# Attention probabilities: normalised into fp16 halves from PSUM and transposed by DMA, with two score banks

**Profile.** One profiled execution on the slowest core, in us unless ns is written; L12 is line 12 of the kernel. 1 busy time (PEld: TensorE's weight loads), 2 busy tenths in 40 slices (PEclk: granted clock), 3 DMA queues, 4 the chain that ended last, 5 costly groups with the idle time before them and its releaser, 6 DMA issues.

```text
span 2674.6 us, 47958 instructions
## 1 busy us (share of the span) xinstructions
PE 2334.5 (87%) x16200; PEld 1378.6 (52%) x16200; DVE 2483.1 (93%) x4173; ACT 1611.3 (60%) x2922; POOL 885.0 (33%) x847
## 2 busy tenths in 40 slices
PE   5899998988989888999988989898899889899854
PEld 2455555555555555555555555555555555555532
DVE  4779999999999999999999999999998999999997
ACT  5557665566666556666556666556666556666630
POOL 2203243333233333233333324333323333323343
PEclk9899999999999999999999999999999999999986
DMA  6000001000010000000000010000000000000000
GB/s 220 17 33 17 33 33 34 25 10 33 32 34 33 26 18 24 34 33 34 32 18 17 33 34 33 34 24 9 33 33 34 33 25 9 32 32 17 17 16 16
DMA packets 46362, 83.60 MB, mean 31 GB/s; under 512 B 9184, under 2 KB 9184, under 8 KB 45536
## 3 DMA queue, kind: packets, MB, share of 16 engines
q1 hardware_dynamic: 43440, 71.36, 7.8%
q10 hardware_dynamic: 2608, 8.39, 0.8%
HBM read 62.96 MB, written 16.78 MB: 30 GB/s over the span
## 4 chain that ended last, share of the span: by engine, by line
DVE 58%; issue 19%; PE 18%; ACT 2%; DVEq 1%; DMA 0%; SPq 0%; POOL 0%; ACTq 0%; POOLq 0%
DVE nmax L972 8%; DVE amaxc L1103 7%; DVE late L1090 6%; DVE pT_l L990 4%; DVE late L1094 4%; PE gen L579 4%; DVE kv L1008 4%; DVE late L1083 4%; PE gen L383 3%; PE gen L384 3%; PE gen L385 3%; DVE late L1075 2%; PE gen L570 2%; DVE kvT_l L1002 2%; DVE late L1025 2%
## 5 line engine op out<-in xcount | busy, mean ns | idle before, releaser
L1328 POOL TENSOR_SCALAR late<-late,cw,cb 128x256 f32<-128x256 f32 x512 | 447.6, 882 | 728.0 <-DVE late L1083 645.3
L714 ACT ACTIVATE probs<-sim_ps,nbias 128x512 f32<-128x512 f32 x512 | 346.8, 683 | 272.3 <-DVE nbias L976 271.9
L1346 POOL TENSOR_TENSOR late<-late,sc 128x1024 f32<-128x1024 f32 x126 | 313.3, 2510 | 583.4 <-ACT sc L786 583.4
L720 ACT ACTIVATE probs<-probs,rinv 128x512 f32<-128x512 f32 x512 | 340.9, 718 | 47.1 <-DVE rinv L983 47.1
L730 ACT ACTIVATE pT_h<-pT_ps 128x1024 f16<-128x1024 f32 x256 | 260.7, 1018 | 129.0 <-PE pT_ps L448 121.7
L448 PE MATMUL pT_ps<-identf,probs 128*128 128x128 f32 x2048 | 277.3, 279 | 55.8 <-DVE pT_l L990 53.5
L972 DVE TENSOR_REDUCE nmax<-sim_ps 128x2 f32<-128x1024 f32 x256 | 310.2, 1212 | 12.6 <-PE sim_ps L436 12.6
L570 PE MATMUL gen<-xqT,wT 128*128 128x256 bf16 x2048 | 271.3, 277 | 55.5 <-DVE kv L1008 49.2
L990 DVE SCALAR_TENSOR_TENSOR pT_l<-pT_ps,pT_h 128x1024 f16<-128x1024 f32 x256 | 310.8, 1214 | 3.8 <-ACT pT_h L730 3.4
L448 PEld LDWEIGHTS pT_ps<-identf,probs 128*128 128x128 f32 x2048 | 222.7, 141 | 132.5 <-issue 110.3
L1090 DVE SCALAR_TENSOR_TENSOR late<-late,cw 128x256 f32<-128x256 f32 x512 | 228.2, 486 | 36.4 <-issue 26.8
(11 more groups left out here) (125 smaller groups left out, 4660.7 us busy)
## 6 DMA issues: line engine op xcount, KB each, us to landing
cin<-in_ctx SPq DMA_DIRECT2D x32, 512.0 KB, 3.3
xin<-in_x SPq DMA_DIRECT2D x32, 512.0 KB, 3.8
late<-in_x SPq DMA_DIRECT2D x32, 512.0 KB, 3.5
out<-late SPq DMA_DIRECT2D x64, 256.0 KB, 2.1
late<-in_L_ffn_w ACTq DMA_DIRECT2D x1, 4096.0 KB, 17.7
wT<-in_L_xattn_Wkv SPq DMA_DIRECT2D x1, 2048.0 KB, 12.0
late<-in_L_ffn_w ACTq DMA_DIRECT2D x1, 2048.0 KB, 8.7
wT<-in_L_ffn_w ACTq DMA_DIRECT2D x1, 2048.0 KB, 8.1
```

Source lines behind the costliest of these rows:

```text
L714: nc.scalar.activation(probs[:, s % 2, h, :], sim_ps[:, h, :], ACT.Exp, bias=nbias[:, s % 2, h:h + 1], scale=SIM_SC, accum_out=psums[:, s ...
L720: nc.scalar.activation(probs[:, s % 2, h, :], probs[:, s % 2, h, :], ACT.Copy, scale=rinv[:, s % 2, h:h + 1]) \
L1328: nc.gpsimd.tensor_scalar(y[:, c, :], u[:, j % 4, c % 2, 1:S + 1], cw[:, c, 1:2], cb[:, c:c + 1], ALU.mult, ALU.add) \
```

**Old kernel.**

| what | value |
|---|---|
| time, median of 2 runs | 2686.62 us (2684.65 to 2688.6) |
| span of the profiled execution | 2674.6 us |
| VectorE (DVE) busy | 2483.1 us (93%) |
| TensorE (PE) busy | 2334.5 us (87%) |
| ScalarE (ACT) busy | 1611.3 us (60%) |
| GpSimd (POOL) busy | 885.0 us (33%) |
| chain that ended last, share of DVE, issue, PE | 58%, 19%, 18% |
| moved by DMA | 83.60 MB, mean 31 GB/s |

**Reference program.**

```python
def attention(x, latents, ...):             # x: context, latents: layernorm(x)
    xn, ln = layernorm(x, gm, bm), layernorm(latents, gl, bl)
    q = ln @ Wq
    k, v = split(concatenate([xn, ln], axis=-2) @ Wkv)
    q = q / scale                           # 8 heads, scale = 64 ** -0.5
    sim = einsum('bhid,bhjd->bhij', q, k)
    attn = softmax(sim - max(sim))
    out = einsum('bhij,bhjd->bhid', attn, v)
    return out @ Wout

def ffn(x, w1, conv_w, conv_b, w2):
    h = bit_linear(x, w1)                   # 8-bit activations, ternary weights, 512 -> 2048
    h = silu(depthwise_conv1d(h, conv_w, conv_b))
    return bit_linear(h, w2)                # 2048 -> 512

x = x + tanh(g_xattn) * attention(ctx, layernorm(x), ...)
x = x + tanh(g_ffn) * ffn(layernorm(x), ...)
```

**Patch.** ScalarE writes the exponentials back into PSUM, where the scores were, and normalises from there into a high fp16 half in SBUF, with the inverse sum multiplied by 4096. VectorE subtracts this half from the normalised PSUM values and writes the low half. One DMA per unit, issued by the SP queue, transposes both halves (128 x 2048 fp16) into the place from which the product with `v` reads them; the eight TensorE transposes of each unit and the two PSUM banks for them go. The scores get two pairs of banks, and the scores of a unit wait until the low half of the unit two before it is written. The sums get a scaling of their own ahead of the reciprocal, and the places of several instructions in the lists of ScalarE and VectorE change.

```diff
--- before.py
+++ after.py
...
-        probs = sb("probs", [P, 2, 2, 2 * S])
+        probs = sb("probs", [P, 2, 2, 2, 2 * S], F16)
...
-        pT_h, pT_l = sb("pT_h", [P, 2, KT, S], F16), sb("pT_l", [P, 2, KT, S], F16)
+        pT = sb("pT", [P, 2, 2, KT, S], F16)
...
-        sim_ps = pb("sim_ps", [P, 2, 512])
-        pT_ps = pb("pT_ps", [P, 2, KT, P])
+        sim_ps = pb("sim_ps", [P, 2, 2, 512])
         pv_ps = pb("pv_ps", [P, 512])
...
+            def transpose_probs(t, s):
+                lag, unit = finished_unit(t, s)
+                b, qt = t - lag, unit % TT
+                sp.wait_ge(sig.p_lo, 2 * (UNITS * b + unit + 1))
+                sp.sem_inc(sig.passed, 1)
+                if due(PAIRS * b + unit // TT):
+                    sp.wait_ge(sig.pv_psum, PAIRS * b + unit // TT)
+                    sp.sem_inc(sig.passed, 1)
+                sp.dma_start_transpose(pT[:, :, :, :, qt * P:(qt + 1) * P].rearrange("p l h k n -> p (l h k) n"),
+                                       probs[:, unit % 2, :, :, :].rearrange("p l h n -> p (l h n)")).then_inc(sig.pT1_landed if unit % 2 else sig.pT0_landed, 16)
+
             def iteration(t, par):
+                b, c = live(t, 1), live(t, 2)
+                if c:
+                    transpose_probs(t, 0)
...
                     sp.dma_start(cin[:, :, :], row(ctx_in, t + 1)).then_inc(sig.ctx_loaded, 16)
+                if b:
+                    transpose_probs(t, 1)
...
                     sp.dma_start(xin[:, :, :], row(x, t + 1)).then_inc(sig.x_loaded, 16)
+                if b:
+                    for s in range(2, UNITS):
+                        transpose_probs(t, s)
...
-                if due(2 * (UNITS * b + s)):
-                    pe.wait_ge(sig.exp_done, 2 * (UNITS * b + s))
+                if due(2 * (UNITS * b + s - 1)):
+                    pe.wait_ge(sig.p_lo, 2 * (UNITS * b + s - 1))
                 for i, (qq, kk) in enumerate(((q_h, k_h), (q_h, k_l), (q_l, k_h))):
                     for h in range(2):
                         r = slice(DH * h, DH * h + DH)
-                        mm = nc.tensor.matmul(sim_ps[:, h, :], qq[k][r, pair, qt * P:(qt + 1) * P], kk[k][r, pair, :],
+                        mm = nc.tensor.matmul(sim_ps[:, s % 2, h, :], qq[k][r, pair, qt * P:(qt + 1) * P], kk[k][r, pair, :],
                                               start=(i == 0), stop=(i == 2))
                 mm.then_inc(sig.sim_psum, 1)
-            def transpose_probs(t, s, par):
-                lag, unit = finished_unit(t, s)
-                n = UNITS * (t - lag) + unit
-                pe.wait_ge(sig.p_normed, 2 * (n + 1))
-                if due(n):
-                    pe.wait_ge(sig.pT_lo, n)
-                for h in range(2):
-                    for kt in range(KT):
-                        mm = nc.tensor.transpose(pT_ps[:, h, kt, :], probs[:, unit % 2, h, kt * P:(kt + 1) * P], identf[:, :])
-                mm.then_inc(sig.pT_psum, 1)
 
             def pv(t, s, par):
                 lag, pair = finished_pair(s)
                 b, k = t - lag, (par + lag) % 2
                 if pair == 0:
                     pe.wait_ge(sig.v_lo, KT * (b + 1))
-                pe.wait_ge(sig.pT_lo, UNITS * b + TT * (pair + 1))
+                pe.wait_ge(sig.pT0_landed, 16 * (PAIRS * b + pair + 1))
+                pe.wait_ge(sig.pT1_landed, 16 * (PAIRS * b + pair + 1))
                 if due(PAIRS * b + pair):
                     pe.wait_ge(sig.oT_lo, PAIRS * b + pair)
                 for kt in range(KT):
-                    for i, (vv, pp) in enumerate(((v_h, pT_h), (v_l, pT_h), (v_h, pT_l))):
+                    for i, (vv, part) in enumerate(((v_h, 0), (v_l, 0), (v_h, 1))):
                         for h in range(2):
                             c = (2 * pair + h) * DH
-                            mm = nc.tensor.matmul(pv_ps[DH * h:DH * h + DH, 0:S], vv[k][:, kt, c:c + DH], pp[:, h, kt, :],
+                            mm = nc.tensor.matmul(pv_ps[DH * h:DH * h + DH, 0:S], vv[k][:, kt, c:c + DH], pT[:, part, h, kt, :],
                                                   start=(kt == 0 and i == 0), stop=(kt == KT - 1 and i == 2))
                 mm.then_inc(sig.pv_psum, 1)
...
             def exp(t, s):
                 n = UNITS * (t - 1) + s
                 act.wait_ge(sig.nbias_ready, n + 1)
-                if due(n - 1):
-                    act.wait_ge(sig.pT_psum, n - 1)
                 for h in range(2):
-                    nc.scalar.activation(probs[:, s % 2, h, :], sim_ps[:, h, :], ACT.Exp, bias=nbias[:, s % 2, h:h + 1], scale=SIM_SC,
+                    nc.scalar.activation(sim_ps[:, s % 2, h, :], sim_ps[:, s % 2, h, :], ACT.Exp, bias=nbias[:, s % 2, h:h + 1], scale=SIM_SC,
                                          accum_out=psums[:, s % 2, h:h + 1]).then_inc(sig.exp_done, 1)
 
-            def normalise(t, s):
-                act.wait_ge(sig.rinv_ready, UNITS * (t - 1) + s + 1)
+            def probs_hi(t, s):
+                n = UNITS * (t - 1) + s
+                act.wait_ge(sig.rinv_ready, n + 1)
+                if due(16 * (PAIRS * (t - 1) + s // 2)):
+                    act.wait_ge(sig.pT1_landed if s % 2 else sig.pT0_landed, 16 * (PAIRS * (t - 1) + s // 2))
                 for h in range(2):
-                    nc.scalar.activation(probs[:, s % 2, h, :], probs[:, s % 2, h, :], ACT.Copy, scale=rinv[:, s % 2, h:h + 1]) \
-                        .then_inc(sig.p_normed, 1)
-
-            def probs_hi(t, s):
-                lag, unit = finished_unit(t, s)
-                n = UNITS * (t - lag) + unit
-                act.wait_ge(sig.pT_psum, n + 1)
-                if due(PAIRS * (t - lag) + unit // TT):
-                    act.wait_ge(sig.pv_psum, PAIRS * (t - lag) + unit // TT)
-                qt = unit % TT
-                nc.scalar.activation(pT_h[:, :, :, qt * P:(qt + 1) * P].rearrange("p h k n -> p (h k) n"),
-                                     pT_ps[:, :, :, :].rearrange("p h k n -> p (h k) n"), ACT.Copy, scale=P_SC).then_inc(sig.pT_hi, 1)
+                    nc.scalar.activation(probs[:, s % 2, 0, h, :], sim_ps[:, s % 2, h, :], ACT.Copy, scale=rinv[:, s % 2, h:h + 1]) \
+                        .then_inc(sig.p_hi, 1)
...
-                    normalise(t, 4)
+                    probs_hi(t, 4)
                     out_hi(t, 5)
-                    normalise(t, 5)
                     probs_hi(t, 5)
                 if c:
...
             def sums_inverse(t, s):
                 n = UNITS * (t - 1) + s
                 dve.wait_ge(sig.exp_done, 2 * (n + 1))
-                if due(2 * (n - 1)):
-                    dve.wait_ge(sig.p_normed, 2 * (n - 1))
-                nc.vector.reciprocal(rinv[:, s % 2, :], psums[:, s % 2, :]).then_inc(sig.rinv_ready, 1)
+                nc.vector.tensor_scalar(sums[:, s % 2, :], psums[:, s % 2, :], 1.0 / P_SC, None, ALU.mult).then_inc(sig.sums_ready, 1)
+                dve.wait_ge(sig.sums_ready, n + 1)
+                nc.vector.reciprocal(rinv[:, s % 2, :], sums[:, s % 2, :]).then_inc(sig.rinv_ready, 1)
 
             def probs_lo(t, s):
                 lag, unit = finished_unit(t, s)
-                qt = unit % TT
-                dve.wait_ge(sig.pT_hi, UNITS * (t - lag) + unit + 1)
-                half = [p[:, :, :, qt * P:(qt + 1) * P].rearrange("p h k n -> p (h k) n") for p in (pT_l, pT_h)]
-                nc.vector.scalar_tensor_tensor(half[0], pT_ps[:, :, :, :].rearrange("p h k n -> p (h k) n"), P_SC, half[1], ALU.mult, ALU.subtract) \
-                    .then_inc(sig.pT_lo, 1)
+                n = UNITS * (t - lag) + unit
+                dve.wait_ge(sig.p_hi, 2 * (n + 1))
+                for h in range(2):
+                    nc.vector.scalar_tensor_tensor(probs[:, unit % 2, 1, h, :], sim_ps[:, unit % 2, h, :], rinv[:, unit % 2, h:h + 1],
+                                                   probs[:, unit % 2, 0, h, :], ALU.mult, ALU.subtract).then_inc(sig.p_lo, 1)
...
@@ -1148,6 +1130,7 @@
                     kv_lo(t, 0)
                 if b:
                     v_lo_(t, 3, par)
+                    probs_lo(t, 1)
                 if d:
                     product(t, 6)
                 if a:
@@ -1162,14 +1145,14 @@
                     scores_max(t, 2)
                 if at(t, 1):
                     mean_unit(1)
-                if b:
-                    probs_lo(t, 1)
                 if d:
                     product(t, 7)
                 if a:
                     kv_lo(t, 2)
                 if d:
                     taps(t, 6)
+                if b:
+                    probs_lo(t, 2)
                 if b:
                     sums_inverse(t, 2)
                 if a:
@@ -1178,7 +1161,6 @@
                     projections_lo()
                 if b:
                     scores_max(t, 3)
-                    probs_lo(t, 2)
                 if c:
                     residual(t, 0, par)
                 if d:
@@ -1191,6 +1173,7 @@
```

(50 more changed lines are left out.)

**Predicted.** VectorE, busy 93% of the span, was taken to bound the kernel. 2687 + 69 (its added work) + 160 (waits, five us for 32 rows) - 35 (TensorE's earlier start) gave about 2880 us, range 2765 to 3080.

**Effect.** Slower: a run takes 14.8% more time than it did.

The changed kernel takes 3083.59 us (median of 2 runs, 3081.58 to 3085.59) against 2686.62 us: the ratio is 1.1477, 95% interval 1.1451 to 1.1503. The span of the profiled execution grew from 2674.6 to 3079.7 us, by 405 us, and the mean granted TensorE clock fell from 0.951 to 0.868 of full speed.

What follows compares the result with a forecast made beforehand.

Steps and rivals of the forecast that it cites:

- TensorE's earlier start: TensorE, freed of its transposes, starts its work earlier: 35 us taken back from the 160 us of added waits.
- Relief of TensorE and ScalarE: TensorE's eight transposes and ScalarE's 1024-wide copy of each unit, which go, are mostly off the path.
- VectorE's added work: Per unit, two narrow subtractions cost 0.07 us more, the scaling of the sums 0.2: 69 us for 256 units.
- The hold of the score banks: Score banks held until the low half is written make score maxima on VectorE wait: together 2 us a row.
- The early low half of unit 4: Moved ahead of the first quantisation, it waits on VectorE for its high half from ScalarE: 2 us a row.
- The transposing DMA: Transpose may need 5 us to land, a plain 512 KB load 3.3; for the last unit 1 us a row.

**Why the prediction had the direction right and the size wrong.**

I forecast 2880 us in a range of 2765 to 3080. The change cost 397 us, twice the 193 that I had summed up, and the time lies 4 us above the range.

**The main cause.** VectorE is the busiest engine before and after the change, and the change gave it more to do and more to wait for, while it relieved TensorE and ScalarE. Of the 405 us by which the span grew, 132 are VectorE's added busy time (2483.1 to 2615.4 us) and 273 its added idle time (191 to 464). Of the added idle time 209 us are waits for TensorE, directly or through ScalarE: 75 ahead of the score maxima, 101 ahead of the two feed-forward products, 33 ahead of keys, values and queries. Another 56 us are waits for the high half of the probabilities, which ScalarE makes. TensorE in turn stood 490 us at the scores until VectorE had written a low half. So the two engines hold each other up.

With four parts of the change undone at once (the hold of the score banks until the low half is written, the early place of one low half, the scaling of the row sums, the transposing DMAs) the kernel took 2885 us, and 216 of the 273 us of idle time were gone. VectorE's work stayed high there, by 119 us alone because the low halves then read a buffer in SBUF beside GpSimd. No one part holds the larger share. Undone one at a time, the parts gave back: 92 us the scaling of the row sums ahead of the reciprocal, 70 us the hold of the score banks, 57 us the early place of one low half (measured with the banks already free), 48 us the transposing DMAs. Filler matmuls that kept TensorE's clock up while it waits gave 72 us, which overlaps with the hold. The 92 and the 57 us are not the prices of these parts in the change: both runs brought one rounding on VectorE ahead of a product of GpSimd, and it took some 50 us less in all than in the changed kernel (74.7) and in the kernel before (75.7). The 2816 us to which the parts add up count this gain twice, and with the four undone at once it did not come.

**TensorE's earlier start, for which I took back 35 us.** This is the step that failed. TensorE doesn't start earlier when its list holds waits for VectorE: in the changed kernel it waits 490 us in all at the scores for low halves. VectorE's idle time ahead of the two feed-forward products grew from 28.2 to 129.5 us, and ahead of keys, values and queries from 40.0 to 73.2. These 134 us stand where I had put a gain of 35, and they are the larger part of what the sum lacked. With the banks free and the low half of unit 4 (the fifth of a row) back at its old place, the wait for the first feed-forward products was 4.6 us in place of 67.5; the others stayed for the most part (42.4 in place of 61.8 for the second products, 53.4 in place of 50.7 for keys and values), and what causes these stays open.

**Relief of TensorE and ScalarE, counted as worth nothing.** The runs agree with this. ScalarE lost 242 us of work (1611.3 to 1368.9), and none of it shows in the time. TensorE lost transposes of 277.3 us, but only 36 us of busy time (2334.5 to 2298.7), since other matmuls became longer: the scores took 272.2 us in place of 212.4.

**VectorE's added work, forecast at 69 us.** The mechanism was right and the term too small. Two narrow low halves cost 0.19 us more than a wide one (1.32 against 1.13 from start to next start), where I had taken 0.07 from a multiply of the same width; in busy time that is 47.6 us. The scaling costs the 0.20 us that I estimated, 46.4 us of busy time in all. The other 38 of the 132 us are the balance of instructions that the change left as they were, above all the rounding of the hidden rows (110.8 to 137.9 us). Without the scaling the kernel was 92 us faster, because a third instruction changed with it: the rounding of the quantised rows then started 0.08 us ahead of GpSimd's product and took 0.69 us, where it had started 0.25 us behind it and taken 2.71. The Trainium skill, SBUF — State Buffer, section "Who interferes with whom", says that VectorE in certain modes and GpSimd take turns at a shared pair of SBUF ports, and that issue order decides who waits; these traces agree, 0.69 against 2.71 us.

**The hold of the score banks, forecast at 2 us a row.** The direct wait was sized well: 75 us more idle time ahead of the score maxima is 2.3 us a row. What I left out is the clock. After a stop of 4.4 us, TensorE's granted clock was 0.55 in the next 3.8 us, the six score matmuls took 1.46 us in place of 0.82, and the matmuls behind them 0.63 in place of 0.38. With filler in the stops the kernel took 3011.7 us. And what I guessed after the result, that freeing the banks would give back some 200 us, was wrong: with the exponentials in a buffer of their own in SBUF it took 3013.1 us, since TensorE then stopped 257 us in all for the quantised rows (102 in the changed kernel) and 185 for the channel maxima (24). With 2200 us of work in a span of 3010 it stops somewhere in any case.

**The early low half of unit 4, forecast at 2 us a row.** This was right in mechanism and in the direct wait, 59.5 us in all where 3.8 had been, 1.7 us a row. I didn't count what follows: VectorE's rounding comes later, and the first feed-forward products with it, for which VectorE then waits. In the kernel with the banks free, moving the low half back took both waits away (64.8 to 6.9 and 43.0 to 4.6 us), and the kernel gained 57 us, with the faster rounding in it and longer low halves against it (401.5 to 478.3 us).

**The transposing DMA, forecast at 5 us to land and 1 us a row.** It lands in 4.3 us, as quick as the plain 512 KB loads beside it (4.1 to 4.5; 3.3 to 3.8 in the kernel before). The Trainium skill, Advanced Engine Details and Errata, section "X-Bar Transpose (TRN2)", says that such transposes are as fast as ordinary DMAs; the trace agrees. Left out, the DMAs gave 48 us, 1.5 us a row, so the term was small by a third. I had reserved the upper end of the range for transposes much slower than plain loads. They were not, so the time passed that end for other reasons.

What stays open is the split between the clock and the stops ahead of it, since the filler, which gave 72 us, left one long stop of a row in place; the price of the bank hold without the SBUF reads of that experiment, which made the low halves 43 us longer; and the prices of the scaling and of the early low half without the faster rounding.

**What to carry to other kernels.**

Work taken from an engine that doesn't set the pace can be worth nothing if the change puts even a two-element instruction, or an earlier wait, into the list of the engine that does: count each added dependent step there, here 0.2 us times 256, before anything that is saved elsewhere. When a buffer's release moves from a fast engine to the slow one, look at what the waiting engine does next: here TensorE's clock was 0.55 behind a stop of 4.4 us, and the matmuls that the slow engine wanted first were the ones that ran at the lower level. Price the waits for everything that the stopped engine makes later, not only for the result at which it stops. And read the place of every instruction of VectorE against GpSimd's long ones, because a shift of 0.3 us decided whether one of them took 0.7 or 2.7 us. Before adding up what single parts give back, look whether two of the runs moved the same third instruction.

**What the runs showed of the hardware that I had not expected.**

- A VectorE pair of 128x512 with both tensor inputs in SBUF took 5.33 us beside GpSimd's 128x1024 products and 1.40 us away from them; with one input in PSUM, as in the changed kernel, none of 512 took over 752 ns, the 60 beside such products among them.
- TensorE ran faster in the whole when it was given more to do: with filler transposes in its waits the kernel took 3011.7 us in place of 3083.6, and the mean granted clock rose from 0.868 to 0.923.
- The DMA transpose of 128x2048 fp16 landed in 4.3 us at the median, 6.2 at most, with 256 of them beside the ordinary traffic.
